# Self attention's probabilities split into high and low halves before the turn instead of after it

## The chip, the cores and the metric

The kernel runs on one core of a Trainium2 chip. What counts is the device time of one execution in microseconds (us); lower is better. The engines are TensorE (PE, with its weight loads PEld), VectorE (DVE), ScalarE (ACT), GpSimd (POOL) and SyncE (SP), which issues the DMAs.

## The reference

A decoder block over x (8 batch items of 100 tokens, width 512, fp32) and a context of 8 x 722 rows: self attention with 16 heads of width 32, cross attention to the context, and a feed-forward layer with adapters, each behind a layer norm. What the change touches is the softmax and its product in self attention:

```python
scores = jnp.einsum('bhqd,bhkd->bhqk', Q, K) / scale
scores = scores + pos_diff[None, None] * log_decay[:, :, None, None]
attn = jax.nn.softmax(scores, axis=-1)
out = jnp.einsum('bhqk,bhkd->bhqd', attn, V).transpose(0, 2, 1, 3).reshape(Bx, Tx, Ex)
```

## The kernel before

Products are made in 16 bit passes: an fp32 operand is split into a high half, hi = fp16(x), and a low half, lo = fp16(x - hi), and three of the four products are added up in PSUM (helper `passes`, L547).

`phase_a` (0 to about 138 us) makes the projections of self attention for all items. `phase_bc` does the rest, and is where the change lies. Each engine walks one hand-written list of steps, `STEPS`, and does its own part of each step; an engine's queue is in order, and semaphores join the engines. `STEPS` is made of `FIRST` (start-up: self attention of items 0 and 1, parts of item 2, cross attention of item 0), of `ORDER` repeated for `PERIODS` 1 to 5 (a "period" below: cross attention of item i, self attention of item i + 2), and of `LAST` (cross attention of the last items and the feed-forward layer). `AHEAD` says by how many items a task runs ahead.

Self attention of item n goes in four groups of four heads (`GROUP`, `NG`), each with these tasks:

- sbias (GpSimd L1001): the decay term into `pdl`; sscore: TensorE makes the scores (L1561), VectorE adds the decay into `sc` (fp32, 100 x 16 x 100, L1289); smax: VectorE's maximum (L1297).
- sexp: ScalarE makes four exps in place in `sc` (L1105, one a head, signals `s_sexp`).
- strans: TensorE waits for `s_sexp` and turns four 100x100 fp32 blocks into a PSUM bank (L1567); ScalarE copies the bank to the high halves `sph` (L1110, `s_shi`); VectorE subtracts them from the bank into the low halves `spl` (L1300, `s_slo`), after which the bank is free.
- sout: TensorE multiplies high and low halves with the values `v1` (L1575 to L1577); VectorE divides by the sums (L1309, L1311).

All of `PJ_TASKS` (k, v, sscore, strans, sout, smean, svar, sturn, sproj and more) share two PSUM banks in turn, so each such product waits until the last reader (`last_read`) of the bank of the task before the last is done. For k (a key projection of cross attention, L547) that is ScalarE's copy (L1073) and then VectorE's low half (L1233).

Around them in a period stand, of cross attention for head h: M (scores for the maximum, TensorE L1514, VectorE L1246), X and W (the maxima spread, VectorE L1254, TensorE L1522, ScalarE L1088), S (TensorE L1532, ScalarE's exps L1097 and L1100 into three `p32` buffers and `ph`, GpSimd's subtraction L995 into `pl`) and O (TensorE L1544 and L1546). c is a piece of the context split by ScalarE (L1067) and GpSimd (L990). snew and sgate are the group norm: VectorE up to L1339, GpSimd L1013 to L1017, VectorE L1344.

The order of a period around the change, in which every engine does its part:

```python
smax0 sbias2 k0 sdev M2 c0 k1 svar c1 sexp0 sbias3 M3 sscore2 X0
snew k2 smax1 k3 smax2 M4 sexp1 W0 k4 strans0 M5 sgate sexp2 sscore3 c2 S0 tnorm0 k5 S1 smax3 M6 k6 sturn O0
S2 M7 O1 X1 strans1 sout0 S3 M8 W1 c3 sexp3 O2 sout1 tnorm1 strans2
```

Of the kernel before, what the change touches and what calls it, by code (L numbers as in the profile page):

```python
# [24 lines left out]
F16 = mybir.dt.float16  # L25
I32 = mybir.dt.int32
ALU = mybir.AluOpType
ACT = mybir.ActivationFunctionType
AX = mybir.AxisListType

B, T, E = 8, 100, 512
H, HD = 16, 32
S = 722
P = 128
# [11 lines left out]
VW = 2 * HD + 1  # L46
# [567 lines left out]
GROUP = HPC  # L614
NG = H // GROUP
# [91 lines left out]
def view(region, at, shape, dt):  # L707

    size, cell = int(np.prod(shape[1:])), 2 if dt == F16 else 4
    own = 2 if region.dtype == F16 else 4  # L710
    t = region[0:shape[0], at // own:(at + size * cell) // own]
    t = t if dt == region.dtype else t.bitcast(dt)
    names = "abcd"[:len(shape) - 1]
    return t if len(names) == 1 else t.rearrange(f"p ({' '.join(names)}) -> p {' '.join(names)}",
                                                 **{k: n for k, n in zip(names[1:], shape[2:])})


def phase_bc(nc, d, keep):

    with ExitStack() as ctx:  # L720
        sb = lambda name, shape, dt: ctx.enter_context(nc.sbuf_tensor("b_" + name, shape, dt))
        sem = lambda name: ctx.enter_context(nc.semaphore("b_" + name))
        ps = ctx.enter_context(nc.psum_tensor("b_ps", [P, 8, 512], F32))
        ST, MX, PV = 2, 5, 7
        ident, cols = keep.ident, keep.cols
        ident16 = sb("ident16", [T, T], F16)
# [21 lines left out]
        own = sb("self", [P, 11984], F16)  # L748
# [4 lines left out]
        pdl = view(own, 16672, (T, 2, GROUP, T), F32)  # L753
        sph = view(own, 19872, (T, 2, GROUP, P), F16)
        spl = view(own, 21920, (T, 2, GROUP, P), F16)

# [72 lines left out]
        s_pdl, s_bias, s_smax, s_sexp = sem("self_decay"), sem("self_biased"), sem("self_max"), sem("self_probs")  # L829
        s_shi, s_slo, s_rec1, s_sout = sem("self_probs_hi"), sem("self_probs_lo"), sem("self_reciprocals"), sem("self_output")  # L830
        s_ogb, s_sum = sem("self_output_biased"), sem("self_sums")
# [15 lines left out]
        def after(eng, s, value):  # L847

            if value >= 1:
                eng.wait_ge(s, value)  # L850
# [124 lines left out]
        def _(pool):  # L975
# [9 lines left out]
            for task, arg, n in STEPS:  # L985
# [11 lines left out]
                elif task == "sbias":  # L997
# [4 lines left out]
                                       keep.ld[:, first:first + GROUP, None].broadcast_to((T, GROUP, T)),  # L1002
                                       ALU.mult).then_inc(s_pdl, 1)
                elif task == "sbv":
                    if n == 0:
# [49 lines left out]
        def _(act):  # L1055
# [4 lines left out]
            for task, arg, n in STEPS:  # L1060
# [41 lines left out]
                elif task == "sexp":  # L1102
# [3 lines left out]
                    ins.then_inc(s_sexp, 1)  # L1106
                elif task == "strans":
                    act.wait_ge(pj_ready, ready_of(task, arg, n))
                    after(act, s_sout, NG * n + arg - 1)
                    act.activation(sph[:, arg % 2, :, 0:T],  # L1110
                                   ps[0:T, bank_of(task, arg, n), 0:GROUP * T].rearrange("p (h t) -> p h t", t=T),
                                   ACT.Copy).then_inc(s_shi, 1)
                elif task == "sdev":
# [97 lines left out]
        def _(dve):  # L1211
# [4 lines left out]
            dve.memset(pl[:, :, :, T:P], 0.0)  # L1216
            dve.memset(sph[:, :, :, T:P], 0.0)
            dve.memset(spl[:, :, :, T:P], 0.0)
            dve.memset(turned[:, :, :, T:P], 0.0)
# [8 lines left out]
            for task, arg, n in STEPS:  # L1228
# [55 lines left out]
                elif task == "sscore":  # L1284
                    group = slice(GROUP * arg, GROUP * (arg + 1))
                    dve.wait_ge(pj_ready, ready_of(task, arg, n))
                    dve.wait_ge(s_pdl, NG * n + arg + 1)
                    after(dve, pj_ready, ready_of("strans", arg, n - 1))
                    dve.scalar_tensor_tensor(out=sc[:, group].rearrange("t h k -> t (h k)"),  # L1289
# [8 lines left out]
                elif task == "strans":  # L1298
                    dve.wait_ge(s_shi, NG * n + arg + 1)
                    dve.tensor_tensor(spl[:, arg % 2, :, 0:T],  # L1300
                                      ps[0:T, bank_of(task, arg, n), 0:GROUP * T].rearrange("p (h t) -> p h t", t=T),
                                      sph[:, arg % 2, :, 0:T], ALU.subtract).then_inc(s_slo, 1)
                elif task == "sout":
# [183 lines left out]
        def _(pe):  # L1487
            pe.wait_ge(s_initd, 5)

            for task, arg, n in STEPS:  # L1490
# [73 lines left out]
                elif task == "strans":  # L1564
                    pe.wait_ge(s_sexp, NG * n + arg + 1)
                    for j in range(GROUP):
                        mm = pe.transpose(ps[0:T, bank, j * T:(j + 1) * T], sc[:, GROUP * arg + j, :], ident[0:T, 0:T])  # L1567
                    mm.then_inc(pj_ready, 1)
                elif task == "sout":
                    pe.wait_ge(s_slo, NG * n + arg + 1)  # L1570
                    pe.wait_ge(s_self[2], 16 * (n + 1))
                    for j in range(GROUP):
                        h = GROUP * arg + j
                        out = ps[:, bank, j * (HD + 1):(j + 1) * (HD + 1)]
                        pe.matmul(out, sph[:, arg % 2, j, :], v1[:, h, 0:HD + 1], start=True, stop=False)  # L1575
                        pe.matmul(out[:, 0:HD], sph[:, arg % 2, j, :], v1[:, h, HD + 1:VW], start=False, stop=False)
                        mm = pe.matmul(out, spl[:, arg % 2, j, :], v1[:, h, 0:HD + 1], start=False, stop=True)  # L1577
                    mm.then_inc(pj_ready, 1)
# [148 lines left out]
```

## Time and profile before

| | |
|---|---|
| three runs | 796.93 us median (794.68 to 799.3) |
| profiled execution | 797.09 us, its span 795.3 us |
| mean granted TensorE clock | 0.961 |
| TensorE busy | 692.3 us, 87% |
| VectorE busy | 564.0 us, 71% |
| ScalarE busy | 485.9 us, 61% |
| GpSimd busy | 462.7 us, 58% |
| chain that ended last, share of TensorE | 58%, of it L547 44% |

Busy times are averages over stages with different limits, so the stages are read apart: the start-up of `phase_bc` from 138 us, the five periods from about 263 us, each of 62.2 us, and the feed-forward layer with its end. A time "a [b]" of an idle engine says how long it stood before the instruction and what ended that. The chain shows what the end waited for; TensorE's steps in it are shorter than the durations of its instructions, since these overlap.

### The profile page before, as it was taken

To read this page: it belongs to the slowest core of one execution; us is meant where nothing else is said; L and a number is where in the kernel's file an instruction comes from. 1 tells how busy PE (TensorE), PEld (TensorE's weight loads), DVE (VectorE), ACT (ScalarE), POOL (GpSimd) and SP (SyncE) were. 2 spreads that over 40 slices of the span, in tenths; PEclk is the share of its full clock that TensorE was granted. 3 is DMA by queue.
4 is the path that set the end of the run, shared out by engine and by line. 5 is a ranking of instruction groups with operands and counts; after the bars stand their busy time and mean duration, and the time that the engine had idled before them with its cause. 6 is when DMAs were issued, how large, how long until landed. Compare 5 with 4: busy or idle time off the path is not lost.

```text
span 795.3 us, 17775 instructions
## 1 busy us (share of the span) xinstructions
PE 692.3 (87%) x6438; PEld 424.0 (53%) x6438; DVE 564.0 (71%) x1061; ACT 485.9 (61%) x1222; POOL 462.7 (58%) x515
## 2 busy tenths in 40 slices
PE   0679976779899999999999999999989979889986
PEld 0345532445566566567567566567546555544543
DVE  4789992555785785696596597488476798767664
ACT  1334651434478487487487587578537789966633
POOL 2247844441377576586577578568535639876830
PEclk9989988779999999999999999999989999999999
DMA  8244626526443444444353353332241341000103
GB/s 256 101 138 139 205 71 158 124 66 107 108 61 84 116 66 98 109 68 95 94 90 92 89 90 89 80 78 72 53 150 43 88 116 55 28 28 15 42 25 113
DMA packets 81362, 73.53 MB, mean 92 GB/s; under 512 B 45757, under 2 KB 70478, under 8 KB 80124
## 3 DMA queue, kind: packets, MB, share of 16 engines
q1 hardware_dynamic: 81004, 71.93, 36.6%
q8 instruction: 52, 0.85, 0.5%
q0 software_dynamic: 272, 0.47, 0.3%
q14 instruction: 34, 0.28, 0.1%
HBM read 42.92 MB, written 9.24 MB: 66 GB/s over the span
## 4 chain that ended last, share of the span: by engine, by line
PE 58%; DVE 9%; POOL 7%; ACT 6%; issue 3%; DVEq 0%; ACTq 0%; POOLq 0%
PE b_ps L547 44%; PE b_ps L1532 3%; PE b_ps L1514 3%; PE b_ps L1544 2%; POOL b_pl L995 2%; ACT b_keys L1073 2%; DVE b_mx L1246 2%; DVE b_keys L1233 2%; PE b_ps L1546 1%; POOL b_keys L1035 1%; DVE b_self L1289 1%; DVE b_v L1422 1%; PE b_ps L1567 1%; POOL k_ch L1046 1%; POOL k_ch L1048 1%
## 5 line engine op out<-in xcount | busy, mean ns | idle before, releaser
L995 POOL TENSOR_TENSOR b_pl<-b_p,b_ph 128x300 f16<-128x300 f32 x256 | 193.0, 777 | 96.4 <-ACT b_ph L1100 96.4
L547 PE MATMUL b_ps<-k_xWkv,k_ch 128*128 128x512 f16 (+1 forms) x576 | 135.3, 386 | 8.9 <-DVE b_self L1223 7.9
L547 PE MATMUL b_ps<-k_ch,k_xWkv 128*128 128x361 f16 x768 | 132.8, 326 | 0.7 <-DVE b_self L1289 0.2
L1246 DVE TENSOR_REDUCE b_mx<-b_ps 100x1 f32<-100x722 f32 x128 | 114.9, 898 | 1.6 <-PE b_ps L1514 1.5
L1097 ACT ACTIVATE b_p<-b_ps 128x300 f32<-128x300 f32 x256 | 110.0, 430 | 9.5 <-PE b_ps L1532 8.8
L1100 ACT ACTIVATE b_ph<-b_ps 128x300 f16<-128x300 f32 x256 | 112.5, 439 | 0.0
L547 PEld LDWEIGHTS b_ps<-k_ch,k_xWkv 128*128 128x128 f16 x768 | 74.8, 100 | 45.0 <-issue 2.3
L547 PEld LDWEIGHTS b_ps<-k_xWkv,k_ch 128*128 128x128 f16 (+1 forms) x576 | 56.8, 103 | 69.3 <-DVE b_self L1223 8.4
L1239 DVE TENSOR_TENSOR b_v<-b_ps,b_v 128x512 f16<-128x512 f32 (+1 forms) x48 | 33.0, 690 | 79.8 <-ACT b_v L1082 79.8
L990 POOL TENSOR_TENSOR k_ch<-b_cst,k_ch 128x361 f16<-128x361 f32 x56 | 50.5, 904 | 66.4 <-ACT k_ch L1067 66.4
L1073 ACT ACTIVATE b_keys<-b_ps,cols 128x361 f16<-128x361 f32 x64 | 36.1, 564 | 80.5 <-PE b_ps L547 79.5
L1514 PE MATMUL b_ps<-b_kst,b_qst 96*128 96x361 f16 x256 | 61.7, 322 | 12.2 <-DVE b_mx L1246 11.4
L1544 PE MATMUL b_ps<-b_v,b_ph 128*128 128x65 f16 (+1 forms) x768 | 63.2, 192 | 2.5 <-POOL b_pl L995 2.3
L1082 ACT ACTIVATE b_v<-b_ps 128x512 f16<-128x512 f32 (+1 forms) x48 | 29.2, 611 | 55.2 <-PE b_ps L547 47.5
L1544 PEld LDWEIGHTS b_ps<-b_v,b_ph 128*128 128x128 f16 (+1 forms) x768 | 55.6, 97 | 10.2 <-POOL b_pl L995 3.4
L1532 PE MATMUL b_ps<-b_qst,b_kst 128*128 128x100 f16 x768 | 56.3, 209 | 3.7 <-ACT b_qst L1088 2.0
L1233 DVE SCALAR_TENSOR_TENSOR b_keys<-b_ps,cols,b_keys 128x361 f16<-128x361 f32 x64 | 38.0, 594 | 29.7 <-ACT b_keys L1073 28.6
L1546 PE MATMUL b_ps<-b_v,b_pl 128*128 128x33 f16 (+1 forms) x768 | 54.6, 179 | 0.0
L257 POOL TENSOR_TENSOR a_qcos<-a_qraw,a_cos 128x400 f32<-128x400 f32 x16 | 23.2, 1450 | 51.5 <-ACT a_qraw L302 51.4
L1546 PEld LDWEIGHTS b_ps<-b_v,b_pl 128*128 128x128 f16 (+1 forms) x768 | 45.4, 97 | 5.7 <-issue 0.2
L1532 PEld LDWEIGHTS b_ps<-b_qst,b_kst 128*128 128x128 f16 x768 | 42.1, 98 | 11.6 <-ACT b_qst L1088 3.1
L1194 ACT ACTIVATE b_v<-b_v 128x400 f32<-128x400 f32 x64 | 34.0, 537 | 20.7 <-DVE b_v L1422 20.3
(272 smaller groups left out, 1472.8 us busy)
## 6 DMA issues: line engine op xcount, KB each, us to landing
b_kst<-b_keys SPq DMA_DIRECT2D x192, 90.2 KB, 2.2
b_cst<-in_ctx SPq DMA_DIRECT2D x56, 180.5 KB, 2.5
b_self<-q SPq DMA_DIRECT2D x24, 100.0 KB, 4.5
b_self<-k SPq DMA_DIRECT2D x24, 100.0 KB, 4.8
b_qst<-b_q SPq DMA_DIRECT2D x96, 25.0 KB, 1.9
b_self<-in_w_enc SPq DMA_DIRECT2D x4, 512.0 KB, 4.2
b_self<-in_w_dec SPq DMA_DIRECT2D x4, 512.0 KB, 3.8
v<-a_vbuf SPq DMA_DIRECT2D x8, 203.1 KB
```

The source lines that it names most:

```text
L547: mm = pe.matmul(out, stationary(a, c), moving(b, c), start=(start and i == 0), stop=(stop and i == len(steps) - 1))
L990: pool.tensor_tensor(dst[:, 1], cst[:, hf], dst[:, 0], ALU.subtract).then_inc(s_clo, 1)
L995: pool.tensor_tensor(pl[:, arg % 2, half, 0:T], p32[:, (2 * H * n + 2 * arg + t) % 3], ph[:, arg % 2, half, 0:T], ALU.subtract).then_inc(s ...
L1073: act.activation(keys[:, oc, 0, hf * SH:(hf + 1) * SH], ps[:, bank_of(task, arg, n), 0:SH], ACT.Identity, bias=cols[:, 3 * C + oc:3 * C + ...
L1097: act.activation(p32[:, (2 * H * n + 2 * arg + t) % 3], src, ACT.Exp, scale=SC).then_inc(s_p32, 1)
L1100: act.activation(ph[:, arg % 2, t * KT // 2:(t + 1) * KT // 2, 0:T], src, ACT.Exp, scale=SC).then_inc(st_free, 1)
L1233: dve.scalar_tensor_tensor(out=keys[:, oc, 1, cut], in0=ps[:, bank_of(task, arg, n), 0:SH], scalar=cols[:, 3 * C + oc:3 * C + oc + 1], in1 ...
L1246: dve.tensor_reduce(mx[:, arg:arg + 1], ps[0:T, MX:MX + 2, 0:SH], AX.XY, ALU.max).then_inc(mx_done, 1)
L1514: mm = pe.matmul(ps[:, MX + hf, 0:SH], qst[0:96, n % 2, arg, :], kst[0:96, arg, hf * SH:(hf + 1) * SH], start=True, stop=True)
L1532: mm = pe.matmul(ps[:, ST + u % 3, k * T:(k + 1) * T], kst[:, arg, kt * P:(kt + 1) * P], qst[:, n % 2, arg, 0:T], start=True, stop=True)
L1544: hi = lambda last: pe.matmul(out, ph[0:m, arg % 2, kt, :], v2[0:m, n % 2, kt, arg, :], start=(kt == 0), stop=last)
L1546: lo = lambda: pe.matmul(out[:, 0:HD + 1], pl[0:m, arg % 2, kt, :], v2[0:m, n % 2, kt, arg, 0:HD + 1], start=False, stop=False)
```

## The change

Of each group's probabilities the high and low halves are made before the turn, on the SBUF side. sexp: after its four exps ScalarE waits for them and for the turn of the group before the last (buffer), and copies `sc` to the high halves in the new tile `shl` (16 bit). GpSimd gets a part of sexp: it waits for that copy and subtracts into the low halves of `shl`; the new semaphore is `s_plo1`. strans: TensorE waits for that and turns eight 16 bit blocks, with the 16 bit identity, into one bank read as 16 bit; VectorE copies all 800 columns into `sphl` with one instruction; ScalarE has no part in strans. sout reads `sphl`. The write of the next item's scores into `sc` waits for GpSimd's subtraction instead of TensorE's turn. One memset takes the place of two, and the scratch memory for software DMA is set to 8192 bytes, which makes room for `shl`.

```diff
-        sph = view(own, 19872, (T, 2, GROUP, P), F16)
-        spl = view(own, 21920, (T, 2, GROUP, P), F16)
+        shl = sb("shl", [T, 2, 2, GROUP, T], F16)
+        sphl = view(own, 19872, (T, 2, 2 * GROUP, P), F16)
...
+                elif task == "sexp":
+                    pool.wait_ge(s_shi, NG * n + arg + 1)
+                    pool.tensor_tensor(shl[:, arg % 2, 1], sc[:, GROUP * arg:GROUP * (arg + 1)], shl[:, arg % 2, 0],
+                                       ALU.subtract).then_inc(s_plo1, 1)
...
                     ins.then_inc(s_sexp, 1)
-                elif task == "strans":
-                    act.wait_ge(pj_ready, ready_of(task, arg, n))
-                    after(act, s_sout, NG * n + arg - 1)
-                    act.activation(sph[:, arg % 2, :, 0:T],
-                                   ps[0:T, bank_of(task, arg, n), 0:GROUP * T].rearrange("p (h t) -> p h t", t=T),
-                                   ACT.Copy).then_inc(s_shi, 1)
+                    act.wait_ge(s_sexp, NG * n + arg + 1)
+                    if arg >= 2 or n >= 1:
+                        task2, arg2, n2 = "strans", (arg - 2) % NG, n if arg >= 2 else n - 1
+                        act.wait_ge(pj_ready, ready_of(task2, arg2, n2))
+                    act.activation(shl[:, arg % 2, 0], sc[:, GROUP * arg:GROUP * (arg + 1)], ACT.Copy).then_inc(s_shi, 1)
...
-                    after(dve, pj_ready, ready_of("strans", arg, n - 1))
+                    after(dve, s_plo1, NG * (n - 1) + arg + 1)
...
                 elif task == "strans":
-                    dve.wait_ge(s_shi, NG * n + arg + 1)
-                    dve.tensor_tensor(spl[:, arg % 2, :, 0:T],
-                                      ps[0:T, bank_of(task, arg, n), 0:GROUP * T].rearrange("p (h t) -> p h t", t=T),
-                                      sph[:, arg % 2, :, 0:T], ALU.subtract).then_inc(s_slo, 1)
+                    dve.wait_ge(pj_ready, ready_of(task, arg, n))
+                    after(dve, s_sout, NG * n + arg - 1)
+                    dve.tensor_copy(sphl[:, arg % 2, :, 0:T],
+                                    ps[0:T, bank_of(task, arg, n), :].bitcast(F16)[:, 0:2 * GROUP * T]
+                                    .rearrange("p (h t) -> p h t", t=T)).then_inc(s_slo, 1)
...
                 elif task == "strans":
-                    pe.wait_ge(s_sexp, NG * n + arg + 1)
-                    for j in range(GROUP):
-                        mm = pe.transpose(ps[0:T, bank, j * T:(j + 1) * T], sc[:, GROUP * arg + j, :], ident[0:T, 0:T])
+                    pe.wait_ge(s_plo1, NG * n + arg + 1)
+                    for j in range(2 * GROUP):
+                        mm = pe.transpose(ps[0:T, bank, :].bitcast(F16)[:, j * T:(j + 1) * T], shl[:, arg % 2, j // GROUP, j % GROUP],
+                                          ident16[:, :])
                     mm.then_inc(pj_ready, 1)
...
-    nc = bacc.Bacc("TRN2", target_bir_lowering=False, num_devices=1)
+    nc = bacc.Bacc("TRN2", target_bir_lowering=False, num_devices=1, dynamic_dma_scratch_size=8192)
```

## Rows read from the trace of the kernel before

**Rows 1.** The page, busy us of each engine, share of the span, instructions.

```profile
PE 692.3 (87%) x6438; PEld 424.0 (53%) x6438; DVE 564.0 (71%) x1061; ACT 485.9 (61%) x1222; POOL 462.7 (58%) x515
```

**Rows 2.** Table by stretches: stretch, us, busy by engine, granted clock, DMA share, GB/s.

```profile
140.00:170.00 30.00, 21.93 (x163) 13.04 (x164) 18.11 (x42) 12.90 (x37) 13.66 (x15) 0.72 0.39 93
...
340.90:403.10 62.20, 59.87 (x675) 39.67 (x673) 44.89 (x87) 43.53 (x123) 41.80 (x51) 1.00 0.42 89
```

**Rows 3.** The chain that ended last, in one period: start, us, engine, tile, line.

```profile
339.07 0.18 PE b_ps L1522 x4
...
341.13 0.57 ACT b_keys L1073
341.72 0.61 DVE b_keys L1233
...
342.38 0.35 PE b_ps L1561 x4
...
358.09 0.34 PE b_ps L1567 x4
```

**Rows 4.** Groups by line: tiles, shapes, count, busy us, mean ns, idle before, releaser.

```profile
L995 POOL TENSOR_TENSOR b_pl<-b_p,b_ph 128x300 f16<-128x300 f32 x256 | 193.0, 777 | 96.4 <-ACT b_ph L1100 96.4
L1246 DVE TENSOR_REDUCE b_mx<-b_ps 100x1 f32<-100x722 f32 x128 | 114.9, 898 | 1.6 <-PE b_ps L1514 1.5
L990 POOL TENSOR_TENSOR k_ch<-b_cst,k_ch 128x361 f16<-128x361 f32 x56 | 50.5, 904 | 66.4 <-ACT k_ch L1067 66.4
L1300 DVE TENSOR_TENSOR b_self<-b_ps,b_self 100x400 f16<-100x400 f32 x32 | 18.2, 567 | 3.9 <-ACT b_self L1110 3.9
L1035 POOL TENSOR_TENSOR b_keys<-b_og,b_keys 128x400 f16<-128x400 f32 x16 | 16.9, 1058 | 3.3 <-ACT b_keys L1188 3.3
L1110 ACT ACTIVATE b_self<-b_ps 100x400 f16<-100x400 f32 x32 | 16.2, 506 | 1.9 <-PE b_ps L1567 1.7
L1188 ACT ACTIVATE b_keys<-b_og 128x400 f16<-128x400 f32 x16 | 8.6, 537 | 0.5
```

**Rows 5.** Timeline of ScalarE in a period: start, us, line, tiles, shapes, count.

```profile
335.53 1.17 ACT L1105 ACTIVATE b_self<-b_self,b_mx 100x100 f32<-100x100 f32 x4
...
339.38 1.19 ACT L1105 ACTIVATE b_self<-b_self,b_mx 100x100 f32<-100x100 f32 x4
340.59 0.50 ACT L1088 ACTIVATE b_qst<-b_ps 1x400 f16<-1x400 f32 x1
...
341.58 0.50 ACT L1110 ACTIVATE b_self<-b_ps 100x400 f16<-100x400 f32 x1
```

**Rows 6.** Timeline of TensorE in the same period, in brackets the idle time before.

```profile
340.93 0.51 PE L1567 MATMUL b_ps<-ident,b_self 100*100 100x100 f32 x4
...
342.38 0.35 PE L1561 MATMUL b_ps<-b_self 96*128 96x100 f16 x4 [0.57 <-DVE b_keys L1233]
...
348.40 0.19 PE L1544 MATMUL b_ps<-b_v,b_ph 128*128 128x65 f16 x1
```

**Rows 7.** Timelines of GpSimd and VectorE in the same period.

```profile
336.53 0.86 POOL L1001 TENSOR_TENSOR b_self<-pd,ld 100x400 f32<-100x400 f32 x1
338.44 1.26 POOL L1013 TENSOR_TENSOR b_og<-b_og,b_rows 100x512 f32<-100x512 f32 x1 [1.05 <-DVE b_og L1339]
...
343.62 1.28 POOL L990 TENSOR_TENSOR k_ch<-b_cst,k_ch 128x361 f16<-128x361 f32 x1 [1.34 <-ACT k_ch L1067]
344.85 3.35 POOL L995 TENSOR_TENSOR b_pl<-b_p,b_ph 128x300 f16<-128x300 f32 x4
...
343.53 0.68 DVE L1344 SCALAR_TENSOR_TENSOR b_og<-b_og,b_gate 100x512 f32<-100x512 f32 x1
```

**Rows 8.** Timelines of ScalarE and TensorE in the start-up, items 0 and 1.

```profile
147.47 2.27 ACT L1105 ACTIVATE b_self<-b_self,b_mx 100x100 f32<-100x100 f32 x8 [1.36 <-DVE b_mx L1297]
...
161.25 1.17 ACT L1105 ACTIVATE b_self<-b_self,b_mx 100x100 f32<-100x100 f32 x4
...
156.09 0.21 PE L1575 MATMUL b_ps<-b_self 100*128 100x33 f16 x1
...
164.71 0.60 PE L1584 MATMUL b_ps<-b_small,b_mean_w 100*128 100x16 f32 x2 [0.86 <-DVE b_self L1300]
```

## What I predicted before the change was run

> **What bounds the kernel now.** I read the page's busy shares first, then the table by stretches, the chain of work that ended last, the timelines of single stretches, and the groups by line for the durations. The profiled execution took 797.09 us, its span is 795.3 us and 1.8 us lie around it; the median of the runs is 796.93 us. My sum is made against 797.09, which is the same number within 0.2 us. TensorE is busy for 692.3 us, 87% of the span; VectorE for 71%, GpSimd for 58% [rows 1]. The touched tasks run from 149 to 545 us: in the start-up (FIRST) for batch items 0 to 2 and in five alike periods (ORDER, n = 3 to 7) of 62.2 us each. In a period TensorE is busy for 59.87 of 62.20 us at the full clock, and GpSimd for 41.80 us; in the start-up it is busy for 21.93 of 30 us, with a granted clock of 0.72 [rows 2]. So in a period nothing is won by taking work off ScalarE or VectorE. Time is won by fewer TensorE cycles or by removing one of the short waits, and it is lost wherever a new delay reaches TensorE. The reader is to see where those waits are: the chain leaves TensorE at 341.13 for ScalarE and then VectorE, and comes back to it at 342.38 [rows 3]; that is one key projection (task k4) whose bank the scores sscore3 need. TensorE stands still for 0.57 us there [rows 6].
>
> **The change part by part.** Each group of four heads (32 groups) goes from exps, TensorE turn, ScalarE copy, VectorE subtraction to exps, ScalarE copy, GpSimd subtraction, TensorE turn, VectorE copy.
>
> TensorE: four turns of 100x100 in fp32 take 0.34 us of the chain, four 16 bit products of the same 100 columns 0.18 us [rows 3]. Eight are 0.36 us against 0.34: +0.02 x 32 = 0.6 us, below what I can read off two rows, so I count nothing (bounds: -1 to +1 us). Where the clock is low both forms stretch alike.
>
> ScalarE: the copy from PSUM is 506 ns; the same 400 elements between two SBUF tiles took 537 ns [rows 4]. The engine is no busier (+1 us over the whole kernel), but the copy is moved: it stood in strans, after a product of TensorE, and stands now at the end of sexp, behind its own exps. Queued behind it in a period: after sexp1 come W0's copy (L1088) and k4's keys (L1073). Today the exps start at 339.38, W0's copy at 340.59 and k4's at 341.13 [rows 5], directly as TensorE ends k4. With the copy in front, W0's copy starts some 0.45 us later (340.59 plus an issue step of the copy), ends at about 341.55, and k4's keys start at 341.55 instead of 341.13. VectorE's half follows, then TensorE's sscore3, which waits for just that bank: **+0.42 us of TensorE's time in each of five periods**. The copy after sexp2 takes the place of strans0's, which goes away in front of it (341.58 [rows 5]), and the one after sexp3 that of strans2's; the one after sexp0 has over two microseconds before sexp1 in which ScalarE does a single copy of keys [rows 5]: no cost for these. What is given back is 0.4 us of ScalarE at strans1 and strans3, which TensorE does not wait for in a period: no gain.
>
> VectorE: the subtraction (567 ns) becomes a copy of 800 16 bit elements that lie in 400 words. Bounds: a read of the same bank of 400 words took 567 ns and the reduction of 722 elements 898 ns, so 331 / 322 = 1.03 ns an element and 155 ns fixed, and 800 elements one by one would be 979 ns [rows 4]. I take 567, as that row reads the same 400 words of the same bank; 979 is kept as a rival. The page "VectorE: DVE Perf Modes" of the Trainium skill (section "Why PSUM operands drop a tier") says that an operand in PSUM limits an operation to two 16 bit elements a cycle and to one if it is fp32; by that rule the copy would be an estimated 155 + 412 = 567 ns, and no row here has a 16 bit read of PSUM. The wait for ScalarE in front of it goes; in all 32 groups it was 3.9 us [rows 4], most of it in the start-up.
>
> GpSimd: it gets 32 subtractions of 100x400. Bounds: 1058 ns for the same form on 128 partitions, and from 904 ns for 361 elements, some 985 ns [rows 4]; I take 1.0 us, 32 us in all, and 4 us more in a period in which it has 20 us free. Its queue is in order, so what stands behind counts. In a period the first subtraction waits for ScalarE's first copy: exps 335.53 to 336.70, copy to 337.25, so it runs to 338.3; sbias3 (today 336.53 [rows 7]) moves behind it, ends at 339.15, and the three steps of snew start 0.7 us later than their 338.44. They end at 342.97 in place of 342.27. Then come two subtractions, of sexp1 and sexp2, back to back, to 344.97, and only then c2, whose start today is 343.62 after a wait of 1.34 us [rows 7]: it is 1.35 us late. Behind c2 are the four subtractions of heads 0 and 1, which end at 348.20 today (344.85 + 3.35). TensorE takes head 1's output at 348.40 [rows 6], so its slack is 0.20 us, to which the 0.42 us from above comes. c2 took 1.28 us here, beside VectorE's gating product (L1344), against a mean of 904 ns [rows 4, 7]; and the four took 3.35 us where the mean of this line, 777 ns [rows 4], gives 3.1: together 0.6 us that need not be there when they come later. So head 1 is late by 0.75 to 1.35 us, and TensorE waits for 0.1 to 0.7 us beyond the 0.42, nearer the lower end as both run apart from that product then. **I take +0.23 us a period.** The page "GPSIMD Engine Reference" of the Trainium skill (section "Key points") says that GpSimd shares its SBUF interfaces with VectorE and is disturbed by operations with two SBUF inputs; the trace agrees in that c2 was longer beside such a product, and by that rule the new subtractions would be an estimated 0.3 us longer where they meet one.
>
> TensorE's wait in strans is now for GpSimd. In a period strans0 has 340.93 - 338.3 = 2.6 us of room [rows 6]; the others come still longer after their exps. So nothing there.
>
> Start-up: item 0 runs its groups one behind the other. ScalarE is the pace: from 147.5 [rows 8], four times (exps 1.1 + 0.1 to drain + copy 0.45) reach 154.1, GpSimd 155.1, eight turns at the lower clock 155.8, copy 156.4, so sout3 starts at 156.5 to 156.9 in place of 156.09 [rows 8]: +0.6 us. Item 1, strans0: exps start at 161.25, so copy, subtraction, turn and copy end at 162.45 + 0.5 + 1.05 + 0.6 + 0.6 = 165.2; today the next product, svar, starts at 164.71 after waiting for VectorE's subtraction [rows 8]: +0.6 us with the semaphores. Items 1 and 2 have more such groups, most with microseconds between exps and turn; for these I put an estimate of 0.4 us (0 to 1). Sum +1.6 us.
>
> Total: 5 x (0.42 + 0.23) = 3.3, and 1.6: 4.9 us. 797.09 + 4.9 = **802.0 us**. The new tile, the single memset and the smaller scratch for software DMA touch no instruction on the path: no cost. Bounds of this case: start-up 0 to 3, a period 0.3 to 1.15 us, so 798.6 to 805.9.
>
> **The rivals.** (a) A VectorE copy at one element at a time, 979 ns, or GpSimd slower beside VectorE. For it: no row shows a 16 bit read of PSUM. In a period k5 starts at once when strans0's bank is free, and the maximum behind strans1 is followed at once by TensorE's next product for one: 0.41 us at each, 5 x 0.8 = 4 us more, 806; with GpSimd's upper end too 809. (b) It is hidden: TensorE is idle for 2.3 us of a period [rows 2], 0.57 of them at sscore3, and if the other 1.7 us of waits take the lateness up, a period stays 62.2 us. Against it: those waits are for VectorE, whose chain is late by the same amount. Only the start-up is left then: 797 to 799. (c) Faster: in the start-up ScalarE's step between turn and output goes, and the bank is free after one operation instead of two. svar waited 0.86 us for VectorE's subtraction [rows 8]; four to five such places in the start-up are 4 us, and if all that went and the front of the chain was hidden, 793. Against: the front of the chain grows by 1.5 us where only 0.5 us goes behind, and the exps were themselves waited for. (d) The fp32 turns cost more than 85 ns each in truth (a wait on the load of fp32 weights): then 32 x 0.1 us go and the result is 799.
>
> **How the numbers follow.** Forecast as summed 0.50; (a) 0.20; (b) and (d) 0.20; (c) 0.10. A difference of 0.5%, 4 us, is about what a measurement of this kernel can tell from no change. Of the forecast's own span (798.6 to 805.9) some 0.6 lies above 801, of (a) all: slower 0.30 + 0.20 = 0.50. Of (c) 0.09 lies below 793: faster 0.09. Same 0.41. The range leaves out the outer half of (c) and of (a): 796 to 808.
>
> **What would show it.** The page after should have some 32 us more on GpSimd, ScalarE as busy as now, VectorE too (567 ns a copy; 13 us more if 979). In a period the wait of sscore3 on the keys should be near 1 us in place of 0.57, W0's copy should start near 341.05 of that clock, and the head 1 product should wait for GpSimd. The period should be 62.8 us in place of 62.2. In the start-up TensorE should wait for GpSimd's subtraction in the turns. The prediction is wrong if the period stays 62.2 us (hidden), if the 800 element copy is near a microsecond, or if the eight turns take far from 0.36 us.

## The result: 2.9% slower, and the profile after

The changed kernel takes 819.44 us (median of four, 815.83 to 824.77) against 796.3 us (794.68 to 799.3) of the kernel before: a ratio of 1.029 [1.022, 1.036]. That is 23 us, where I had forecast 5, and it lies outside my range of 796 to 808. The profiled execution took 821.93 us with a span of 820.1 us, 24.8 us more than the span of before.

The page of the changed kernel: busy us, share of the span and instructions by engine, and the shares of the chain that ended last (before, TensorE had 58% of that chain).

```profile
PE 698.1 (85%) x6566; PEld 428.4 (52%) x6566; DVE 578.8 (71%) x1060; ACT 490.9 (60%) x1222; POOL 493.6 (60%) x547
...
PE 44%; DVE 13%; ACT 10%; POOL 7%; issue 7%; DMA 1%; SPq 1%; DVEq 0%; ACTq 0%; POOLq 0%
```

Against [rows 1], GpSimd has 31 us more, as forecast, and ScalarE 5 us, where I had forecast 1. VectorE has 15 us more, where I had forecast none, and it has one instruction less.

The same two stretches as in [rows 2], first the start-up, then one period, from one gating product of VectorE to the next, and behind them another period of the same kernel:

```profile
140.00:170.00 30.00, 19.57 (x174) 12.97 (x173) 16.95 (x38) 13.48 (x37) 16.18 (x19) 0.68 0.44 103
484.35:549.87 65.52, 60.20 (x690) 39.51 (x689) 47.42 (x87) 44.22 (x123) 45.97 (x55) 1.00 0.40 85
351.79:418.85 67.06, 61.75 (x690) 40.89 (x689) 47.52 (x88) 44.33 (x123) 45.99 (x55) 0.97 0.39 83
```

A period is 65.52 us in place of 62.20. TensorE's work in it is the same (60.20 against 59.87), so it is idle for 3 us more. GpSimd has the forecast 4 us more. VectorE does the same 87 instructions and needs 2.5 us longer for them. The period of 67.06 us had a granted clock of 0.97 instead of 1.00, and TensorE's work in it took 1.55 us longer; that is its whole difference from the others.

Taking the starts of the eight gating products (L1348, before L1344) as marks, the 24.8 us of span lie so: 4.9 ahead of the third mark (286.3 against 281.4), 3.34, 4.89, 3.33, 3.35 and 2.77 in the five intervals that follow, which makes 17.7, and 2.2 after the last mark.

The groups by line that answer to [rows 4], with the two of VectorE that grew, L1257 and L1271. First those two as they were in the kernel before, where their lines are L1254 and L1268:

```profile
L1254 DVE TENSOR_SCALAR b_wrow<-b_mx 100x4 f16<-100x4 f32 x32 | 15.4, 481 | 0.5
L1268 DVE TENSOR_TENSOR b_o<-b_osb 100x512 f32<-100x512 f32 x8 | 6.7, 835 | 0.0
```

And the changed kernel:

```profile
L1007 POOL TENSOR_TENSOR b_shl<-b_self,b_shl 100x400 f16<-100x400 f32 x32 | 33.9, 1066 | 27.8 <-ACT b_shl L1116 27.8
L1257 DVE TENSOR_SCALAR b_wrow<-b_mx 100x4 f16<-100x4 f32 x32 | 26.9, 840 | 0.5
L1571 PE MATMUL b_ps<-b_ident,b_shl 100*100 100x100 f16 x256 | 19.3, 223 | 6.7 <-POOL b_shl L1007 5.7 <-DVE b_keys L1236 0.9
L1271 DVE TENSOR_TENSOR b_o<-b_osb 100x512 f32<-100x512 f32 x8 | 18.3, 2289 | 0.0
L1304 DVE COPY b_self<-b_ps 100x800 f16<-100x800 f16 x32 | 18.1, 567 | 3.9 <-PE b_ps L1571 3.9
```

The operations that the change adds are as costed. VectorE's copy of 800 elements took 567 ns, GpSimd's subtraction 1066, ScalarE's copy 537. What grew are two instructions of VectorE that the change doesn't touch: L1271, a sum of cross attention's numerators, by 11.6 us over its eight, and L1257, which scales four columns, by 11.5 us over its 32. Other lines that it doesn't touch got shorter, as the scaling L1369 of the second layer norm (924 ns in the mean before, 593 after), so VectorE as a whole has 15 us more and not 23.

The timelines of one period show where. Columns: start, us of the run of instructions, engine, line, tiles, count, in brackets the idle time before. First VectorE, then GpSimd, then ScalarE, then TensorE. The line at 484.50 is the second of the two instructions at 483.60, read by itself:

```profile
484.35 0.73 DVE L1348 SCALAR_TENSOR_TENSOR b_og<-b_og,b_gate 100x512 f32<-100x512 f32 x1
...
485.66 2.99 DVE L1271 TENSOR_TENSOR b_o<-b_osb 100x512 f32<-100x512 f32 x1
...
492.28 0.31 DVE L1257 TENSOR_SCALAR b_wrow<-b_mx 100x4 f16<-100x4 f32 x1
...
503.12 2.77 DVE L1257 TENSOR_SCALAR b_wrow<-b_mx 100x4 f16<-100x4 f32 x1
...
482.37 1.26 POOL L1022 TENSOR_TENSOR b_x<-b_x,b_rows 100x512 f32<-100x512 f32 x1
483.60 2.30 POOL L1007 TENSOR_TENSOR b_shl<-b_self,b_shl 100x400 f16<-100x400 f32 x2
484.50 1.40 POOL L1007 TENSOR_TENSOR b_shl<-b_self,b_shl 100x400 f16<-100x400 f32 x1
485.86 0.82 POOL L991 TENSOR_TENSOR k_ch<-b_cst,k_ch 128x361 f16<-128x361 f32 x1
486.63 3.35 POOL L996 TENSOR_TENSOR b_pl<-b_p,b_ph 128x300 f16<-128x300 f32 x4
...
498.44 2.91 POOL L996 TENSOR_TENSOR b_pl<-b_p,b_ph 128x300 f16<-128x300 f32 x4
...
502.13 1.47 POOL L996 TENSOR_TENSOR b_pl<-b_p,b_ph 128x300 f16<-128x300 f32 x2
503.55 0.88 POOL L991 TENSOR_TENSOR k_ch<-b_cst,k_ch 128x361 f16<-128x361 f32 x1
504.38 1.47 POOL L996 TENSOR_TENSOR b_pl<-b_p,b_ph 128x300 f16<-128x300 f32 x2
...
480.87 0.54 ACT L1116 ACTIVATE b_shl<-b_self 100x400 f16<-100x400 f32 x1
481.43 0.50 ACT L1093 ACTIVATE b_qst<-b_ps 1x400 f16<-1x400 f32 x1
...
481.34 0.54 PE L1571 MATMUL b_ps<-b_ident,b_shl 100*100 100x100 f16 x8
...
483.20 0.35 PE L1565 MATMUL b_ps<-b_self 96*128 96x100 f16 x4 [0.97 <-DVE b_keys L1236]
...
489.21 0.56 PE L1595 MATMUL b_ps<-ident,b_og 100*128 100x100 f32 x4 [1.08 <-DVE b_keys L1236]
...
505.94 0.35 PE L1526 MATMUL b_ps<-b_ident,b_wrow 100*128 100x100 f16 x4 [0.57 <-DVE b_wrow L1257]
...
507.22 0.53 PE L1595 MATMUL b_ps<-ident,b_work 100*128 100x100 f32 x4 [0.93 <-DVE b_work L1369]
```

Two instructions of VectorE stand long beside runs of GpSimd that have no gap in them. The four-column scaling takes 0.31 us at 492.28, where GpSimd's run ends 0.3 us later, and 2.77 us at 503.12; there it ends at 505.89, and GpSimd's run ends at 504.38 + 1.47 = 505.85. The sum L1271 starts at 485.66, ends at 488.65, and would take 0.66. GpSimd works from 482.37 to 489.98 without a gap; its four subtractions at 486.63 take 3.35 us where four others of this period take 2.91 (L996, 498.44), so it gave way in them once, near 488, and that is when VectorE's sum got through. It gave way earlier in the same run too: the gating product starts at 484.35, within the first of the two new subtractions, and takes only 0.73 us, and it is the second one, at 484.50, that is drawn out (1.40 us). So a run without a gap can hold VectorE, but does not always do so.

Behind the sum TensorE stands for 1.08 us where it did not stand before, behind the scaling, at 505.94, for 0.57, and then for 0.93 for L1369, which follows the scaling late. The first idle time, 0.97 in place of 0.57, is the ScalarE step of my prediction. These four come to 3.0 us, which is all of TensorE's added idle time in a period, and three of the four, 2.6 us, stand behind the two held instructions.

Before, the same sum L1268 took 0.66 us, though GpSimd worked beside it as well:

```profile
344.77 0.66 DVE L1268 TENSOR_TENSOR b_o<-b_osb 100x512 f32<-100x512 f32 x1
```

There GpSimd had waited 1.34 us ahead of c2 [rows 7]. The gating product came first and c2 was the one drawn out (1.28 us); the sum started 0.1 us before c2 ended and got in behind it, and the four subtractions after it were drawn out (3.35 us). The new subtractions fill just that wait.

The page "SBUF — State Buffer" of the Trainium skill (section "SBUF: two separate sides") says that GpSimd and VectorE share one pair of ports, which goes as an exclusive lock, for a whole instruction, to the one that starts first, against a VectorE operation that has two SBUF inputs or runs in a 2-port mode. The trace agrees that the two exclude each other and that the later one waits wholly (2.99 in place of 0.66 us), but here the wait goes past the end of one instruction of GpSimd, none of which lasts over 1.4 us.

### The profile page after: what moved, and what is told of

It reads as the page before. It is cut to its first block, busy times and chain, and to the rows that moved or that the text cites. A ratio compares the mean times of both kernels' runs of the same rounds, so it can differ in the third digit from the quotient of the medians.

```text
span 820.1 us, 18092 instructions
## 1 busy us (share of the span) xinstructions
PE 698.1 (85%) x6566; PEld 428.4 (52%) x6566; DVE 578.8 (71%) x1060; ACT 490.9 (60%) x1222; POOL 493.6 (60%) x547
## 4 chain that ended last, share of the span: by engine, by line
PE 44%; DVE 13%; ACT 10%; POOL 7%; issue 7%; DMA 1%; SPq 1%; DVEq 0%; ACTq 0%; POOLq 0%
PE b_ps L547 34%; ACT b_self L1110 2%; PE b_ps L1536 2%; POOL b_pl L996 2%; DVE b_mx L1249 2%; PE b_ps L1518 2%; PE b_ps L1548 2%; DVE b_wrow L1257 2%; ACT b_keys L1078 2%; DVE b_keys L1236 1%; POOL b_o L1057 1%; DVE b_self L1292 1%; ACT b_ph L1105 1%; POOL b_shl L1007 1%; PE b_ps L1550 1%
## 5 line engine op out<-in xcount | busy, mean ns | idle before, releaser
L996 POOL TENSOR_TENSOR b_pl<-b_p,b_ph 128x300 f16<-128x300 f32 x256 | 192.2, 774 | 88.9 <-ACT b_ph L1105 88.6
L547 PE MATMUL b_ps<-k_ch,k_xWkv 128*128 128x361 f16 x768 | 135.2, 330 | 0.7 <-DVE b_self L1292 0.2
L1007 POOL TENSOR_TENSOR b_shl<-b_self,b_shl 100x400 f16<-100x400 f32 x32 | 33.9, 1066 | 27.8 <-ACT b_shl L1116 27.8
```

The costliest lines, as they stand in the source:

```text
L547: mm = pe.matmul(out, stationary(a, c), moving(b, c), start=(start and i == 0), stop=(stop and i == len(steps) - 1))
L996: pool.tensor_tensor(pl[:, arg % 2, half, 0:T], p32[:, (2 * H * n + 2 * arg + t) % 3], ph[:, arg % 2, half, 0:T], ALU.subtract).then_inc(s ...
```

## The experiments

Three theories. **A:** VectorE's operations that read SBUF twice, or in its fast form, are held while GpSimd runs subtractions one behind the other; the added ones make these runs long. **B:** GpSimd's queue is late, and TensorE waits for what stands behind the subtractions. **C:** the moved ScalarE copy and the changed turns. "Period" is the distance of two gating products in the first four of the five intervals, at a granted clock of 1.00; before it is 62.17 us, in the changed kernel 65.52. Each ratio is against runs of the kernel before made beside that experiment.

**1. The change without its GpSimd part** (low halves zero, everything else as in the changed kernel):

```diff
-                elif task == "sexp":
-                    pool.wait_ge(s_shi, NG * n + arg + 1)
-                    pool.tensor_tensor(shl[:, arg % 2, 1], sc[...], shl[:, arg % 2, 0], ALU.subtract)...
...
-                    pe.wait_ge(s_plo1, NG * n + arg + 1)
+                    pe.wait_ge(s_shi, NG * n + arg + 1)
...
+            dve.memset(shl[:, :, 1], 0.0)
```

> The changed kernel without GpSimd's subtraction (the low halves stay zero, so this part of the result is left out); ScalarE's moved copy, the eight turns and VectorE's one copy stay. Theory A: VectorE's operations on SBUF are drawn out while GpSimd works without a gap (2.99 us instead of 0.66 for L1268, 2.77 instead of 0.34 for L1254 in one period), and the new subtraction closes the gaps. Then the period goes from 65.5 to 62.6 us (only the 0.42 us of ScalarE's moved copy stay) and the time from 819 to about 800. Theory B: GpSimd's queue is late by itself, and TensorE waits for its results: the same 800. Theory C: the moved copy and the longer way to the turn cost it: the period stays over 64.5 us, 812 or more.

Measured: 804.99 us, ratio 1.010 [1.007, 1.013], period 62.76. VectorE's timeline in this kernel:

```profile
473.69 0.67 DVE L1268 TENSOR_TENSOR b_o<-b_osb 100x512 f32<-100x512 f32 x1
...
489.86 0.34 DVE L1254 TENSOR_SCALAR b_wrow<-b_mx 100x4 f16<-100x4 f32 x1
...
533.40 0.59 DVE L1233 SCALAR_TENSOR_TENSOR b_keys<-b_ps,cols,b_keys 128x361 f16<-128x361 f32 x1 [1.00 <-ACT b_keys L1074]
```

The two long instructions are back at their old length, and 65.52 - 62.76 = 2.76 us of each period are the subtraction's doing, by A or B. What C has is the remainder, 0.6 us a period against 62.17 (the wait of 1.00 for ScalarE's keys is the moved copy), and the start-up is taken up with the prediction below.

**2. A scaling that isn't held.** In the changed kernel the four columns of `wrow` are written by a reduction over a single element:

```diff
-MS = 256.0
+MS = 1.0
...
-                    dve.tensor_scalar(wrow[:, :, 96], mx[...], -1.0 / MS, None, ALU.mult)
+                    dve.tensor_reduce(wrow[:, :, 96], mx[:, GROUP * arg:GROUP * (arg + 1), None], AX.X, ALU.max, negate=True)
```

> The changed kernel, in which the four-element scaling of the maxima (L1257 of the changed kernel, a tensor_scalar on SBUF) is a tensor_reduce over one element with the sign turned (and the constant 256 is 1). Theory A: if it is this kind of operation that GpSimd's work holds up, its row falls from 2.77 to under 0.3 us, the period by 1.3 us to 64.2, and the time by 7 us to 812. Theory B and C: nothing changes, 819.

Measured: 809.9 us, 1.020 [1.015, 1.024], period 64.52. The groups by line of this kernel:

```profile
L1369 DVE TENSOR_SCALAR b_work<-b_x,b_mv,b_ln 100x512 f32<-100x512 f32 x8 | 12.5, 1568 | 0.3
...
L1257 DVE TENSOR_REDUCE b_wrow<-b_mx 100x4 f16<-100x4 f32 x32 | 5.3, 166 | 0.5
```

GpSimd's queue is unchanged, yet a period is 1.0 us shorter: A, for this one instruction. L1271 is as long as in the changed kernel (2294 ns in the mean). All 32 reductions take 0.16 to 0.17 us, so a reduction isn't held. Part of the gain goes back, since a later `tensor_scalar` between SBUF tiles, L1369, is now the one that meets the run (593 ns in the mean in the changed kernel, 1568 here).

**3. The other held instruction, the sum L1271 (step tnorm0), at another place.**

```diff
-... sscore3 c2 S0 tnorm0 k5 S1 ...
+... sscore3 c2 S0 k5 S1 ...
-... smean smax0 sbias2 k0 ...
+... smean smax0 sbias2 tnorm0 k0 ...
```

> The changed kernel with tnorm0 (VectorE's sum of two SBUF tiles, L1271) moved in the order of a period from before k5 to before k0, where GpSimd has a gap. Theory A: the sum falls from 2.99 to about 0.7 us, the period by about 1.2 us to 64.3, and the time by 6 us to 813. Theory B: GpSimd is as late as before, no change, 819. Theory C: no change.

Measured: 814.71 us, 1.021 [1.016, 1.026], period 64.31 (one of the intervals is 65.72, at a granted clock of 0.97). L1271 takes 0.63 us, L1257 still 2.78. Again a period shrinks by a good microsecond, without less work on any engine.

**4. The subtraction added to the kernel before,** whose result nobody uses there but the next write of `sc`, which waits for it:

```diff
+                elif task == "sexp":
+                    pool.wait_ge(s_sexp, NG * n + arg + 1)
+                    after(pool, s_plo1, NG * n + arg - 1)
+                    pool.tensor_tensor(shl[:, arg % 2, 1], sc[...], shl[:, arg % 2, 0], ALU.subtract).then_inc(s_plo1, 1)
```

> The kernel before with one more subtraction of 100x400 on GpSimd in each sexp, whose result nobody reads and for which no other engine waits before the next item. Theory A: GpSimd's time alone makes the loss: the period goes from 62.2 to about 65 us, the time from 796 to 810 or more. Theory B: the same queue is late, so 800 to 812. Theory C: 797, as the order of copies and turns is the old one.

Measured: 823.84 us, 1.036 [1.032, 1.040], period 66.48, and 67.8 to 68.1 in the three intervals after it, which had a granted clock of 0.97. Timelines of VectorE, GpSimd and TensorE:

```profile
481.73 4.81 DVE L1352 SCALAR_TENSOR_TENSOR b_og<-b_og,b_gate 100x512 f32<-100x512 f32 x1
...
480.45 1.92 POOL L1008 TENSOR_TENSOR b_shl<-b_self,b_shl 100x400 f16<-100x400 f32 x2
482.32 0.83 POOL L991 TENSOR_TENSOR k_ch<-b_cst,k_ch 128x361 f16<-128x361 f32 x1
483.10 2.90 POOL L996 TENSOR_TENSOR b_pl<-b_p,b_ph 128x300 f16<-128x300 f32 x4
...
487.09 3.06 PE L547 MATMUL b_ps<-k_ch,k_xWkv 128*128 128x361 f16 x12 [3.43 <-DVE b_self L1297]
```

With all of C left out, the subtraction alone costs a period 4.3 us at the full clock, more than the whole change's 3.35. Here it is the gating product, 0.68 us before, that starts within a run and gets through when the run ends: GpSimd's last operation ends at 486.00, and 486.00 + 0.6 is about where the product ends (486.54). Six instructions of GpSimd passed it, the one then running and five more. TensorE then stands 3.43 us for VectorE, and in the whole period only 0.2 us for GpSimd: A, and not B.

**5 and 6. Short gaps in GpSimd's queue,** in the changed kernel (5) and in the one before (6, without the third line): GpSimd waits for its own operation before it takes the next.

```diff
+                    pool.wait_ge(s_clo, q + 1)
...
+                        pool.wait_ge(s_pl, 2 * H * n + 2 * arg + t + 1)
...
+                    pool.wait_ge(s_plo1, NG * n + arg + 1)
```

> The changed kernel, in which GpSimd waits for the end of each of its own subtractions (c, the halves of cross attention's probabilities, the new one) before the next, so that there is a short gap between them. Theory A1: VectorE's operation gets in at any gap; then L1271 and L1257 fall to under 1.3 us in every period, the period to 63 to 64 us and the time to about 808. Theory A2: a gap between instructions is not enough, VectorE waits until GpSimd has nothing more to do for longer; then the two stay at 2.99 and 2.77 us and the gaps only add some, 820 or more.

> The kernel before with the same waits. A1: the few held operations of before (L1365 1.15 us against 0.55, L1254 0.63 us against 0.19) get shorter, at most 1 us a period, 793 to 797. A2: 797 or a little slower, as each GpSimd operation starts about 0.06 us later.

Measured: (5) 816.7 us, 1.025 [1.022, 1.028], period 64.43; (6) 797.65 us, 1.001 [0.999, 1.003], period 62.27. VectorE's and TensorE's timelines in (5):

```profile
479.01 0.79 DVE L1274 TENSOR_TENSOR b_o<-b_osb 100x512 f32<-100x512 f32 x1
...
496.68 0.17 DVE L1260 TENSOR_SCALAR b_wrow<-b_mx 100x4 f16<-100x4 f32 x1
...
482.29 0.19 PE L1551 MATMUL b_ps<-b_v,b_ph 128*128 128x65 f16 x1 [0.68 <-POOL b_pl L997]
```

With gaps between the same operations the two instructions are held no longer: 2.99 becomes 0.79 us and 2.77 becomes 0.17. (Shorter holds stay, as 1.16 us of L1372, the second layer norm's scaling, which takes 0.55 alone.) So it isn't how much GpSimd works, it is that its operations follow without a gap. But the period stays at 64.43: GpSimd's own subtractions L997 are drawn out and it loses the gaps' time, and TensorE waits for it at the outputs of heads, 1.6 us in this period. B exists too, then, once GpSimd is made later than it is in the changed kernel; there, none of TensorE's waits over 0.2 us in a period is for GpSimd. In (6) the gaps shorten L1365, the same layer norm scaling in the kernel before, from 1.15 to 0.56 us, and the time stays the same: that hold was not in TensorE's way.

**7. GpSimd busy without reading.** As 4, but with a memset in place of the subtraction:

```diff
+                    pool.memset(<shl as 100 x 800 fp32>, 0.0).then_inc(s_plo1, 1)
```

> The kernel before with one more memset of 100x800 words on GpSimd in each sexp instead of the extra subtraction: it writes SBUF and reads nothing. If reading two tiles on GpSimd is what holds VectorE, the rows stay short (gate 0.68 us, where the extra subtraction made it 4.81) and the time is 796 to 800. If any work of GpSimd without a gap does it, the gate row is near 4.8 us again and the time over 815.

Measured: 799.27 us, 1.002 [1.000, 1.004], period 62.17. The group by line:

```profile
L1008 POOL MEMSET b_shl<- 100x800 f32 x32 | 24.5, 765 | 20.1 <-ACT b_self L1110 20.0
```

24.5 us of GpSimd's time at the same place in its queue, and no period is longer. Being occupied, then, is not the cause, and neither is lateness of this size. The smaller scratch memory of the change is in this run too, and costs nothing.

**8. The subtraction on VectorE,** as a step of its own ahead of each turn:

```diff
+                elif task == "slow":
+                    dve.wait_ge(s_shi, NG * n + arg + 1)
+                    dve.tensor_tensor(shl[:, arg % 2, 1], sc[...], shl[:, arg % 2, 0], ALU.subtract).then_inc(s_plo1, 1)
```

> The changed kernel with the new subtraction on VectorE (a step of its own before each turn) instead of GpSimd. Theory A: the runs of GpSimd's work have their gaps again, L1271 and L1257 are at 0.7 us and less; what stays is the moved ScalarE copy (0.6 us a period, as without the subtraction) and 0.6 us of VectorE for each group, of which I expect half exposed: period 63 to 64 us, time 802 to 810. Theory B (GpSimd's queue) expects the same; theory C (turns and copies) 815 or more.

Measured: 815.0 us, 1.022 [1.020, 1.024], period 63.36. Groups by line:

```profile
L1294 DVE TENSOR_TENSOR b_shl<-b_self,b_shl 100x400 f16<-100x400 f32 x32 | 27.3, 852 | 0.0
```

The periods are 2.2 us shorter than the change's, though the busier engine got the work; the rest is lost in the start-up, where VectorE is in TensorE's way and the turns stand 19.5 us for it. The 852 ns are a mean over holds: the shortest of the 32 took 557 ns and the longest 1652, against 567 for the subtraction that read the PSUM bank [rows 4]. So this subtraction, which has two SBUF inputs, is itself drawn out beside GpSimd.

**9 and 10. The change with both held instructions out of the way** (2 and 3 together), and the same with ScalarE's copy as a step `shigh`, which for group 1 stands behind k4:

```diff
-... M4 sexp1 W0 k4 strans0 ...
+... M4 sexp1 W0 k4 shigh1 strans0 ...
```

> The changed kernel with both edits, the reduction for the scaling and tnorm0 moved. Theory A alone: the two add up, the period goes from 65.5 to 65.5 - 1.0 - 1.2 = 63.3 us (one operation, the scaling of ln2, may still be held for 1.5 us as it was with the reduction alone), the time to 806. Theory B (GpSimd's queue itself late) keeps a part that neither edit takes: the period then stays over 64 us, 810 or more, with TensorE waiting for GpSimd's subtraction in front of a head's output.

> As the run with both edits, and ScalarE's copy of the high halves of group 1 behind k4 instead of in front of W0 (a step of its own). My step on ScalarE: keys of k4 start 0.42 us earlier again and the period is 0.4 us shorter than in the run with both edits alone, 2 us in all. If the moved copy costs nothing: the same period within 0.1 us.

Measured: (9) 806.43 us, 1.012 [1.009, 1.016], period 63.30; (10) 807.74 us, 1.013 [1.010, 1.016], period 63.31. Timelines of VectorE and TensorE, (9) and then (10):

```profile
492.33 0.16 DVE L1257 TENSOR_REDUCE b_wrow<-b_mx 100x4 f16<-100x4 f32 x1
...
493.24 2.11 DVE L1369 TENSOR_SCALAR b_work<-b_x,b_mv,b_ln 100x512 f32<-100x512 f32 x1
...
537.00 0.35 PE L1565 MATMUL b_ps<-b_self 96*128 96x100 f16 x4 [0.98 <-DVE b_keys L1236]
```

```profile
537.72 0.35 PE L1566 MATMUL b_ps<-b_self 96*128 96x100 f16 x4 [0.57 <-DVE b_keys L1237]
...
538.87 1.08 DVE L1349 SCALAR_TENSOR_TENSOR b_og<-b_og,b_gate 100x512 f32<-100x512 f32 x1
```

(9) does the change's whole arithmetic, with the subtractions where they are, and takes back 2.2 of its 3.35 us a period; L1271 takes 0.63 us and L1257 0.16. What is left are two waits of TensorE: 0.98 in place of 0.57 us for the keys, which is C, and 0.73 us behind L1369, which is now held (2.11 us). Together they make the 1.13 us. (10) missed: the wait of 0.98 us went back to 0.57 as intended, but then the gating product comes upon GpSimd's run and takes 1.08 us instead of 0.68, and the period stays.

**11. One input instead of two.** As 4, but GpSimd copies the same 400 fp32 elements to 16 bit:

```diff
+                    pool.tensor_copy(shl[:, arg % 2, 1], sc[...]).then_inc(s_plo1, 1)
```

> The kernel before with a copy of 100x400 (fp32 to 16 bit, one tile read) on GpSimd in each sexp in place of the extra subtraction. If it is the second tile read that holds VectorE, the gate row is 0.68 us and the time as before, 795 to 800. If any read on GpSimd does it, the gate row is over 3 us and the time over 810.

Measured: 795.01 us, 0.998 [0.995, 1.001], period 62.43. Timelines of VectorE and GpSimd:

```profile
459.70 0.39 DVE L1343 SCALAR_TENSOR_TENSOR b_small<-b_small 100x16 f32<-100x16 f32 x1
...
466.58 0.74 DVE L1350 SCALAR_TENSOR_TENSOR b_og<-b_og,b_gate 100x512 f32<-100x512 f32 x1
...
459.55 0.52 POOL L1008 CAST b_shl<-b_self 100x400 f16<-100x400 f32 x1 [0.18 <-ACT b_self L1110]
...
466.25 0.52 POOL L1008 CAST b_shl<-b_self 100x400 f16<-100x400 f32 x1 [0.45 <-ACT b_self L1110]
466.74 1.26 POOL L991 TENSOR_TENSOR k_ch<-b_cst,k_ch 128x361 f16<-128x361 f32 x1
```

The gating product starts while the copy runs and takes 0.74 us, and it is c2 that is drawn out, to 1.26: GpSimd waits, not VectorE. But a copy does hold VectorE: at 459.70 a small operation of VectorE with two SBUF inputs takes 0.39 us and ends with the copy (459.55 + 0.52), where beside the memset of (7), at the same place, it took 0.17. At that place in (4) it took 0.83 us and ended with the subtraction. So reading one input is enough to hold, for as long as the instruction runs. The copy is half as long as the subtraction and leaves a gap ahead of it, so this run doesn't say why the gating product got through here and not in (4); that a copy at this place costs next to nothing (0.26 us a period, and the same time), it does say.

**12. The reduction in the kernel before,** as a candidate for a gain (`wrow` is held there a little as well, 0.63 to 0.66 us in place of 0.17 twice a period):

> The kernel before with the scaling of the maxima as a reduction. Theory A: its 32 rows fall from 15.4 to 5.3 us on VectorE; in a period only one of them stands in the chain (0.63 us against 0.17), so 0.3 us a period, 1 to 4 us in all: 793 to 796. Else 797.

Measured: 795.96 us, 1.000 [0.997, 1.002], period 61.93. The period is 0.24 us shorter, but five times that is 1.2 us, which twelve runs don't tell from nothing. No version tried beats the kernel before.

## Why the prediction was wrong

**Held.** VectorE's copy from PSUM: forecast 567 ns, measured 567, so rival (a) with its 979 ns is out. The eight turns of a group: 0.54 us in the timeline of a period (481.34) against 0.51 for four fp32 ones [rows 6]; over all 32 groups the turns keep TensorE busy for 19.3 us against 17.8, which is 0.5 us above my bound of +1. GpSimd's 32 us more: 31. ScalarE's moved copy: W0's copy right behind it, sscore3's wait 0.97 in place of 0.57, that is +0.40 against my +0.42; without the subtraction a period is 0.6 us longer than before (experiment 1). Rival (b), all hidden, is out by that row. No sign of (c) or (d).

**The step that failed** is the one headed GpSimd: "I take +0.23 us a period." It costs the subtraction as time in GpSimd's queue and looks only for who waits behind it there. The wait that it forecast, of TensorE at head 1's output for GpSimd, isn't in the changed kernel's period. The runs show that in a period the subtraction's price is on VectorE: 2.76 us a period with it against without (experiment 1), of it 1.0 by the four-column scaling alone (2) and 1.2 by the sum L1271 alone (3), and 2.2 by both (9). The long holds go away with gaps between the same operations (5), do not come with a memset of 765 ns in their place (7), and come in full, 4.81 us in one piece, when the subtraction is put into the kernel before (4). In that step I weighed the sharing of ports only for what it does to the new subtractions (0.3 us longer), that is, in one direction. It goes both ways, and the rows for the other direction were there: c2, drawn out to 1.28 us beside the gating product [rows 7], showed that the two engines exclude each other; and VectorE's `wrow` scaling, four columns, had a mean of 481 ns (the first of the two rows of before above) where its shortest took 170. A four-column operation of varying length with no wait recorded pointed at such a hold. I had not read that row.

**The start-up** was a sum that came out too small: +1.6 us forecast (bounds 0 to 3). The third mark is 4.9 us later, but 1.1 of that stands already at the first exps of self attention (148.60 against 147.47), before any step that the change touches. That start is no part of the change: over all kernels tried the first exps start between 144.7 and 149.9 us. From them to the third mark the changed kernel takes 3.8 us more: 1.2 to the last output of item 0 (I had 0.6), 1.3 to item 1's svar (0.6), and 1.3 for the rest (0.4). Without the subtraction (experiment 1) the same distance is 0.5 us longer than before, so nearly all of the 3.8 comes with the subtraction. By which way isn't separated there: no run takes only TensorE's waits for GpSimd away, and the turns do wait for it, 5.7 us in all 32 groups (L1571), as forecast. TensorE's timeline of the changed kernel there, the first turn and one of item 1:

```profile
151.51 0.90 PE L1571 MATMUL b_ps<-b_ident,b_shl 100*100 100x100 f16 x8 [2.06 <-POOL b_shl L1007]
...
166.79 0.90 PE L1571 MATMUL b_ps<-b_ident,b_shl 100*100 100x100 f16 x8 [2.00 <-POOL b_shl L1007]
```

**Put together:** my terms for five periods were 2.1 for ScalarE and 1.2 for GpSimd. Measured, without the subtraction the five intervals are 2.4 us longer in sum, and the subtraction adds 15.3. The first is right by a few tenths. The second is wrong by more than tenfold, also without the 1.6 us of the 15.3 that go with the lower clock of one interval, and it is most of the miss. The misses all point one way, and none made up for another.

**Left open:** why the granted clock was 0.97 in one of the changed kernel's first four intervals (67.06 us), in one of experiment 3 and in three of experiment 4, while it was 1.00 in the first four intervals before; the idle time may have a part in it, which no run tests. The 2.2 us after the last mark aren't explained either; that stretch lasts 204.9 to 212.6 us among the kernels tried, with no order that follows the edits. And at which boundary of its instructions GpSimd lets VectorE through isn't known: it did so at the first boundary for the gating product in the changed kernel (484.50) and for the sum in the kernel before (344.85), at the fourth for the sum in the changed kernel (near 488), and at none for the gating product in experiment 4.

## What to carry to other kernels

Before work is put on GpSimd, look not only at its queue but at what VectorE does in the same microseconds: an operation of VectorE with two SBUF inputs, and even a scaling of four columns between SBUF tiles, can be held for as long as GpSimd's subtractions follow without a gap, up to 4.8 us in one piece here. A wait in GpSimd's queue that looks like free room can be what lets VectorE through, and filling it takes that away. The sign to look for in a profile is a small VectorE operation whose length varies (0.17 to 0.66 us in the periods before the change) with no wait recorded; here a reduction, an operation that reads PSUM, or another place in the order avoided it. And a hold costs only where TensorE waits behind it (experiment 6).

## What the runs showed of the hardware that I had not expected

- One VectorE instruction was held past six instructions of GpSimd, 4.81 us in place of 0.68 (experiment 4); not until the running instruction ended, but until the run did. In other places VectorE got in at the first boundary of such a run (0.73 us at 484.35 in the changed kernel).
- Size doesn't protect: `tensor_scalar` on 4 columns took 2.77 us. Its form does: `tensor_reduce` on the same 4 columns took 0.16 to 0.17 us in all 32 places (experiment 2), and none of the copies and subtractions that read PSUM was longer than before.
- A memset of 765 ns on GpSimd (7) held nothing, while a copy with one input (11) held a small VectorE operation until its own end (0.39 us in place of 0.17), and a subtraction at the same place (4) did so too (0.83 us).
- A subtraction of 400 elements on VectorE from two SBUF tiles took 557 ns at the shortest and 1652 at the longest (8); from PSUM and SBUF it took 567 ns.
- A copy out of PSUM of 800 16 bit elements in 400 words takes 567 ns, the same as 400 fp32 elements. The page "VectorE: DVE Perf Modes" of the Trainium skill (section "Why PSUM operands drop a tier") has two 16 bit elements a cycle as the limit there, and the measurement agrees with it.
